# Small-level products, inverse products and column sums as 32-wide blocks in column tiles

## What was changed

The first five levels compute only the four 32x32 diagonal blocks of each 128-token block: a matmul for each, with 32 weight columns, that writes its own 32 output partitions. Their storage A and the new AqD are 32 columns wide, and the masks 16 columns for each level. Level 5 computes two blocks of 32 rows and 64 columns, and level 6 puts two token blocks on the two halves of the partitions. `mult_1` has four 32x32 matmuls in place of one of 128x128 weights. The column sums have four matmuls of 32 tokens in place of one of 128. ScalarE spreads AqD into AqT with four copies once in a head, and it takes level 6 out of PSUM with four copies in place of two.

```
-            A = hb("A", [P, SMALL, NB, P])
+            A = hb("A", [P, SMALL, NB, 32])
+            AqD = hb("AqD", [P, NB, 32])
...
-                        px64 = pX[0:64, :].rearrange("p (n k i) -> p n k i", n=NB, k=2)
-                        act.copy(A6[:, :, :], px64[:, :, 0, :])
-                        act.copy(AqT[0:64, :, 64:128], px64[:, :, 1, :]).then_inc(s_big, 1)
+                        px64 = pX[:, 0:HALF].rearrange("p (m k i) -> p m k i", m=NB // 2, k=2)
+                        for u in range(2):
+                            r = slice(64 * u, 64 * u + 64)
+                            act.copy(A6.rearrange("p (m u) i -> p m u i", u=2)[:, :, u, :], px64[r, :, 0, :])
+                            last = act.copy(AqT.rearrange("p (m u) i -> p m u i", u=2)[0:64, :, u, 64:128],
+                                            px64[r, :, 1, :])
+                        last.then_inc(s_big, 1)
...
                         rows(h, 0)
+                        act.wait_ge(s_ev, nth(s_ev, h, 6))
+                        for q in range(4):
+                            r = slice(32 * q, 32 * q + 32)
+                            last = act.copy(AqT[r, :, r], AqD[r, :, :])
+                        last.then_inc(s_spread, 1)
...
-                        for q in range(4):
-                            r = slice(32 * q, 32 * q + 32)
-                            last = dve.copy_predicated(AqT[r, :, r],
-                                                       masks[r, SMALL * 64:].unsqueeze(1).to_broadcast([32, NB, 32]),
-                                                       pW[r, HALF:HALF + NB * 32].rearrange("p (n i) -> p n i", n=NB))
-                        last.then_inc(s_ev, 1)
+                        dve.copy_predicated(AqD[:, :, :],
+                                            masks[:, SMALL * 16:].unsqueeze(1).to_broadcast([P, NB, 32]),
+                                            pW[:, HALF:HALF + NB * 32].rearrange("p (n i) -> p n i", n=NB))\
+                           .then_inc(s_ev, 1)
...
-                        ps = (pX, pW)[lv % 2].rearrange("p (n k m s) -> p n k m s", k=2, m=64 // s, s=s)
-                        m = mk[lv].rearrange("p (m s) -> p m s", s=s).unsqueeze(1).to_broadcast([P, NB, 64 // s, s])
+                        ps = (pX, pW)[lv % 2][:, 0:NB * 32].rearrange("p (n k m s) -> p n k m s", k=2, m=16 // s, s=s)
+                        m = mk[lv].rearrange("p (m s) -> p m s", s=s).unsqueeze(1).to_broadcast([P, NB, 16 // s, s])
                         to = [t.rearrange("p n (m u s) -> p n m u s", u=2, s=s)[:, :, :, 1, :]
-                              for t in (A[:, lv, :, :], AqT)]
+                              for t in (A[:, lv, :, :], AqD)]
...
+                    def column_sums(t, c0):
+
+                        for n in range(NB):
+                            for q in range(4):
+                                t0 = n * P + 32 * q
+                                last = pe.matmul(pW[32 * q:32 * q + 32, c0 + n:c0 + n + 1], t[:, t0:t0 + 32],
+                                                 ones[:, 0:1], start=True, stop=True)
+                        return last
...
-                        if lv < 7:
-                            rows = P if lv < 6 else 64
-                            mv_ = kq.rearrange("p k (m u s) -> p k m u s", u=2, s=s)
+                        mv_ = kq.rearrange("p k (m u s) -> p k m u s", u=2, s=s)
+                        if lv < SMALL:
                             for n in range(4 * part, 4 * part + 4):
-                                m0 = n * P // (2 * s)
-                                last = pe.matmul(ps[0:rows, n * P:(n + 1) * P], kq[:, 0, n * P:n * P + rows],
-                                                 mv_[:, :, m0:m0 + 64 // s, 1, :], start=True, stop=True)
+                                for q in range(4):
+                                    t0 = n * P + 32 * q
+                                    m0 = t0 // (2 * s)
+                                    last = pe.matmul(ps[32 * q:32 * q + 32, n * 32:(n + 1) * 32],
+                                                     kq[:, 0, t0:t0 + 32], mv_[:, :, m0:m0 + 16 // s, 1, :],
+                                                     start=True, stop=True)
+                        elif lv == 5:
+                            for n in range(4 * part, 4 * part + 4):
+                                for q in (0, 2):
+                                    t0 = n * P + 32 * q
+                                    last = pe.matmul(ps[32 * q:32 * q + 32, n * 64:(n + 1) * 64],
+                                                     kq[:, 0, t0:t0 + 32], mv_[:, :, t0 // 64, 1, :],
+                                                     start=True, stop=True)
+                        elif lv == 6:
+                            for n in range(4 * part, 4 * part + 4):
+                                p0, m = 64 * (n % 2), n // 2
+                                last = pe.matmul(ps[p0:p0 + 64, m * P:(m + 1) * P], kq[:, 0, n * P:n * P + 64],
+                                                 mv_[:, :, n, 1, :], start=True, stop=True)
...
                             if lv < SMALL:
-                                last = pe.matmul(pM1[:, n * 32:(n + 1) * 32], A[:, lv, n, :], X[:, n, :],
-                                                 start=True, stop=True)
+                                for q in range(4):
+                                    r = slice(32 * q, 32 * q + 32)
+                                    last = pe.matmul(pM1[r, n * 32:(n + 1) * 32], A[r, lv, n, :], X[r, n, :],
+                                                     start=True, stop=True)
...
-                        pe.wait_ge(s_ev, nth(s_ev, h, 6))
+                        pe.wait_ge(s_spread, nth(s_spread, h, 1))
...
-                        for m in range(NB):
-                            last = pe.matmul(pW[:, m:m + 1], sqz[:, m * P:(m + 1) * P], ones[:, 0:1],
-                                             start=True, stop=True)
-                        last.then_inc(s_ssz, 1)
+                        column_sums(sqz, 0).then_inc(s_ssz, 1)
```

More of the change, by code:

```diff
@@ L38, in shape_constants @@
     floats = np.concatenate([ident, ident32], axis=1)
-    masks = np.zeros((P, SMALL * 64 + 32), np.int32)
+    masks = np.zeros((P, SMALL * 16 + 32), np.int32)
     for lv in range(SMALL):
         s = 1 << lv
-        for c in range(64):
+        for c in range(16):
             i = (c // s) * 2 * s + s + c % s
             for j in range(P):
-                masks[j, lv * 64 + c] = int(j // (2 * s) == i // (2 * s) and j % (2 * s) < s)
-    masks[:, SMALL * 64:] = ident32.astype(np.int32)
+                masks[j, lv * 16 + c] = int((j % 32) // (2 * s) == i // (2 * s) and j % (2 * s) < s)
+    masks[:, SMALL * 16:] = ident32.astype(np.int32)
     return floats, masks
@@ L75, in build @@
         consts = sb("consts", [P, P + 32])
-        masks = sb("masks", [P, SMALL * 64 + 32], I32)
+        masks = sb("masks", [P, SMALL * 16 + 32], I32)
         ident, ident32 = consts[:, 0:P], consts[:, P:P + 32]
@@ L204, in build @@
             s_root, s_rms, s_qscaled = hsem("s_root", 2), hsem("s_rms", 1), hsem("s_qscaled", 8)
+            s_spread = hsem("s_spread", 1)
             s_zero = sem("s_zero")
@@ L318, in _ @@
                     pool.tensor_tensor(rstd[:, :], veps[:, :], halfs[:, 0, :], ALU.pow).then_inc(s_rstd, 1)
-                    for t in (A, AqT, XC):
+                    for t in (A, AqD, AqT, XC):
                         last = pool.memset(t, 0.0)
@@ L434, in body @@
                         act.wait_ge(s_A, nth(s_A, h, 7))
-                        pa = pW.rearrange("p (n k q i) -> p n k q i", n=NB, k=2, q=2)
+                        pa = pW[:, 0:HALF].rearrange("p (n k i) -> p n k i", n=NB, k=2)
                         for q in range(2):
                             r = slice(64 * q, 64 * q + 32)
-                            act.copy(A5[r, :, :], pa[r, :, 0, q, :])
-                            last = act.copy(AqT[r, :, 64 * q + 32:64 * q + 64], pa[r, :, 1, q, :])
+                            act.copy(A5[r, :, :], pa[r, :, 0, :])
+                            last = act.copy(AqT[r, :, 64 * q + 32:64 * q + 64], pa[r, :, 1, :])
                         last.then_inc(s_big, 1)
@@ L552, in _ @@
                     dve.wait_ge(s_zero, 1)
-                    mk = [masks[:, lv * 64:(lv + 1) * 64] for lv in range(SMALL)]
+                    mk = [masks[:, lv * 16:(lv + 1) * 16] for lv in range(SMALL)]
                     def fir(h, k, acc, ps, sh):
@@ L786, in project @@
                             last.then_inc(s_proj, 1)
+                    def column_sums(t, c0):
[5 more added lines that the diff above has]
+                        return last
                     def squares(h, k, t):
                         pe.wait_ge(s_sq, nth(s_sq, h, k + 1))
[L790 to L793, removed]
+                        column_sums(t, k * NB).then_inc(s_ss, 1)
```

## The computation

```
def step(S, inp):
    qt, kt, vt, gt, bt = inp
    S = S * jnp.exp(gt)[..., None]
    err = jnp.einsum('bhk,bhkv->bhv', kt, S)
    delta = bt[..., None] * (vt - err)
    S = S + kt[..., None] * delta[:, :, None, :]
    ot = jnp.einsum('bhk,bhkv->bhv', qt, S)
    return (S, ot)
q = _l2norm(q) * SCALE
k = _l2norm(k)
...
y = o * jax.nn.silu(gate)
y = y * jax.lax.rsqrt(jnp.mean(y * y, -1, keepdims=True) + EPS) * norm_w
return y.reshape(B, T, H * DV) @ Wo
```

## The kernel as it stood

| | |
|---|---|
| time, median of 3 | 1397.57 us |
| the profiled execution's span | 1394.7 us, 32226 instructions |
| TensorE matmul busy | 1272.9 us (91%) |
| TensorE weight load busy | 995.1 us (71%) |
| VectorE busy | 913.1 us (65%) |
| ScalarE busy | 426.8 us (31%) |
| GpSimd busy | 312.1 us (22%) |
| start of the first inverse product in three consecutive levels of one head | 603.27, 607.72, 612.17 us |
| scaling of the keys, VectorE, L587 | mean 1373 ns, 1.21 us in the middle levels |
| subtraction from X, VectorE, L636, and transpose, L638 | 0.42 us and 0.45 us |
| copy to M1, ScalarE, L432 | mean 373 ns |
| scaling of the queries, GpSimd, L339 | mean 1633 ns |

### Profiler output for the unedited kernel

The page is one execution under the profiler, slowest core; times in us unless marked ns, Lnnn a source line. Parts: engine busy times, 40 slices in busy tenths (PEclk is TensorE's granted clock), DMA queues, the critical chain, the costliest instruction groups (busy, mean ns, idle before and its releaser), DMA issues. The chain is left out here.

```text
span 1394.7 us, 32226 instructions
## 1 busy us (share of the span) xinstructions
PE 1272.9 (91%) x13028; PEld 995.1 (71%) x13028; DVE 913.1 (65%) x1298; ACT 426.8 (31%) x754; POOL 312.1 (22%) x190
## 2 busy tenths in 40 slices
PE   5659999999999999999999999999999999679998
PEld 4247787878787878787878786878686868544445
DVE  5895757575757575757575757675767676266663
ACT  1222333233233333333333323232323232033220
POOL 2021323131323222222222222323131313000000
PEclk9779999999999999999999999999999999689999
DMA  3063131313131313131313121312131210005551
GB/s 108 16 236 130 47 94 46 90 49 90 49 90 49 90 49 90 49 90 49 90 49 90 49 90 49 90 49 90 47 92 49 90 43 2 9 11 191 188 184 55
DMA packets 45046, 108.85 MB, mean 78 GB/s; under 512 B 7104, under 2 KB 20928, under 8 KB 45024
## 3 DMA queue, kind: packets, MB, share of 16 engines
q1 hardware_dynamic: 45024, 108.55, 25.1%
HBM read 103.16 MB, written 5.37 MB: 78 GB/s over the span
## 5 line engine op out<-in xcount | busy, mean ns | idle before, releaser
L339 POOL TENSOR_TENSOR KQ<-dec,Q 128x512 f32<-128x512 f32 x128 | 208.3, 1633 | 684.6 <-ACT Q L395 481.9
L587 DVE TENSOR_TENSOR KQ<-dec,K 128x1024 f32<-128x1024 f32 x128 | 175.7, 1373 | 3.4 <-PE pW L830 2.9
L830 PE MATMUL pW<-KQ 128*128 128x128 f32 x768 | 135.7, 336 | 33.2 <-DVE sse L571 31.6
L853 PE MATMUL pM<-X,A 128*128 128x32 f32 x1280 | 151.4, 272 | 6.4 <-DVE X L636 6.3
L853 PEld LDWEIGHTS pM<-X,A 128*128 128x128 f32 x1280 | 150.9, 193 | 8.2 <-issue 8.1
L647 DVE TENSOR_TENSOR R<-R,pM 64x512 f32<-64x512 f32 (+1 forms) x48 | 33.1, 690 | 173.1 <-PE pM L901 167.6
L830 PEld LDWEIGHTS pW<-KQ 128*128 128x128 f32 x768 | 119.3, 239 | 38.0 <-issue 36.5
L830 PE MATMUL pX<-KQ 128*128 128x128 f32 (+1 forms) x1024 | 142.2, 284 | 1.0 <-DVE KQ L587 0.2
L783 PE MATMUL pX<-hT,wh 128*128 128x512 f32 x256 | 129.0, 629 | 13.4 <-DVE K L563 11.2
L830 PEld LDWEIGHTS pX<-KQ 128*128 128x128 f32 (+1 forms) x1024 | 120.6, 179 | 4.3 <-issue 1.2
L427 ACT ACTIVATE R<-pM,kn 128x128 f32<-128x128 f32 x128 | 34.8, 383 | 238.2 <-PE pM L945 238.2
(11 more groups left out here) (214 smaller groups left out, 2186.4 us busy)
## 6 DMA issues: line engine op xcount, KB each, us to landing
dec<-decay_dram SPq DMA_DIRECT2D x128, 512.0 KB
cwb<-route_dram SPq DMA_DIRECT2D x32, 512.0 KB, 4.2
wh<-Wh_dram SPq DMA_DIRECT2D x16, 512.0 KB, 3.3
decay_dram<-dec SPq DMA_DIRECT2D x8, 512.0 KB, 7.0
w<-w_dram SPq DMA_DIRECT2D x64, 64.0 KB, 2.0
wo<-Wo_dram SPq DMA_DIRECT2D x16, 128.0 KB, 2.0
dec<-wmod_dram SPq DMA_DIRECT2D x1, 1536.0 KB, 6.4
x<-x_dram SPq DMA_DIRECT2D x1, 1024.0 KB, 9.1
```

Of the source, the lines that this page charges most:

```text
L339: pool.tensor_tensor(later(KQ[:, lv % 2, 1, :], s), later(dec[:, lv, :], s), later(Q[:, :], s), ALU.mult).then_inc(s_qscaled, 1)
L587: dve.tensor_tensor(KQ[:, lv % 2, 0, :], dec[:, lv, :], K[:, :], ALU.mult).then_inc(s_scaled, 1)
L830: last = pe.matmul(ps[0:rows, n * P:(n + 1) * P], kq[:, 0, n * P:n * P + rows], mv_[:, :, m0:m0 + 64 // s, 1, :], start=True, stop=True)
L853: last = pe.matmul(pM1[:, n * 32:(n + 1) * 32], A[:, lv, n, :], X[:, n, :], start=True, stop=True)
```

## Expected

TensorE was taken to bound the kernel in the head loop; savings of 10.7 us a head, less 1.5 for waits and clock, left 9.2 by 16 heads, 147 us, giving 1250 us, range 1205 to 1300.

## Timing with the edit

Change in run time: +9.2%.

The kernel takes 1529.84 us, the median of 4 runs (1515.56 to 1532.17), against 1398.02 us before in the same comparison. The ratio is 1.0919, with a 95% interval of 1.0869 to 1.0969: 9% slower, where 10.5% faster was forecast.

A forecast was written before the change was run, and what follows sets the result against it.

The forecast's parts named there:

- The price of the blocks: Small levels: 64 instructions of 32-wide blocks take about 0.75 us; inverse product 1.87 to 0.75, half level 0.9 to 0.38.
- own-key pick: Path to the next head: the four own-key picks fall from 1.77 to about 0.45 us.
- The step that failed: Small levels: TensorE's part falls from 4.45 to about 2.3 us, a level takes 3.0; 1.4 off in four levels, 5.8.
- the chain's part of the step: Small levels: inverse product, ScalarE copy, second product, subtraction and hand-overs take about 2.8 us, VectorE close; 3.0 taken.
- 1.5 us a head: Allowance against the gain: TensorE waits more and its clock falls, taking back 1.5 us of the 10.7 a head.
- its rival: Small levels: gaps hold 1.2 GHz, 5.3 us a level, about 1425 us; chance of slower by over 0.2%: 0.03.
- One term: Path to the next head, ending in the wait for the norms: shorter column sums and own-key picks save 2.4 us.
- The output norm's shorter sums: Path to the next head: the output norm's column sums fall from 1.84 to about 0.75 us.

## Looking back

### Why the forecast was wrong

**The main cause.** The change cuts TensorE's work into so many small instructions that the engine waits for the instructions themselves. A head has 1420 matmul instructions in place of 780, with as many weight loads. The code of the head loop no longer stays on the engine and is fetched again in every head: 207 instruction packets against 15, 13 of them in every turn of the loop. In the levels 256 of these small instructions are used up in less time than their successors take to come, so TensorE stands still in mid-stream for up to 4.9 us. The waits for issue (waits with no releaser in the profile) that the kernel after lists at its matmuls sum to 209 us; before, none were listed. 193.5 us of them are 112 stops in the middle of equal matmuls, and every one ends 1.15 to 1.62 us after an instruction packet has landed. That is more than the 132 us lost. As an estimate, a head takes 79.3 us on average, 12.8 of them waits for issue in the levels; without these it would take 66.5 us at the same low clock, against 70.2 before. So the stops, and not the lower clock alone, turn the gain into a loss, though part of such waits would turn into others. The proof by experiment: with half of the blocks' work left out and a loop as short as before, the kernel took 1231.91 us with 16 packets; the same kernel with less work still, but 288 instructions more in the loop, took 1312.32 us with 144 packets.

**The price of the blocks was right.** The forecast took 64 small instructions at about 0.75 us from neighbours of the same shape, and a half level's 32 at 0.38. After the change, at full clock, the column sums took 0.71 us, and a half level's products 0.45 us up to the start of the next group, or 0.61 with their tail. The own-key pick fell from 1.77 to 0.43 us.

**The step that failed** was the level: TensorE's part of it was to fall from 4.45 to about 2.3 us, and then the chain through ScalarE and VectorE was to set it at 3.0 us. The step added up how long the instructions run and never asked how many there are and where they come from. The inverse products of four consecutive levels began at 737.68, 743.32, 754.45 and 759.58 us, so 5.6, 11.1 and 5.1 us apart, and the stretch of all levels, on average over the heads, grew from 31.7 to 38.8 us instead of shrinking by 8. Where the code did fit, with half of the blocks left out, the chain's part of the step came out about right: a level took 3.2 to 3.4 us with TensorE waiting for VectorE, and the stretch 22.8 us. TensorE's 2.3 us with all blocks and the code on the engine was never seen.

**The clock added to the loss, and its cost was set too low.** The forecast gave it 1.5 us a head and named as its rival that gaps hold the clock at 1.2 GHz throughout the levels, 1425 us. That rival had the side right and part of the mechanism: the levels of the head looked at ran at a granted clock of 0.50, the lower of the two levels, 1.2 GHz, and the projections behind them took 27.9 us instead of 24.6 as they began at that level. What the rival lacked are the stops for code. The Trainium skill (TensorE: Matmul & The Clock Gate, Part 1) says that an engine that idles drops to 1.2 GHz. The traces fit: in the head looked at TensorE waited 5.27 us ahead of the level 1 products (2.15 us before the change), those already ran at the lower level (64 in 1.08 us, where the 64 own-key products of the same shape had taken 0.76), and the clock stayed there through all levels. It fell, then, before the first stop. What kept it down is not shown: with half of the blocks left out and no refetching the levels also ran at 0.63 on average, against 0.90 before the change, and that kernel was still 12% faster than before. And refetching costs without much help of the clock: with the new inverse product in three levels only, the clock was 0.914 and the kernel 4% slower.

**One term was mis-sized on its own.** The stretch from the output norm's sums to the level 1 products was to shrink by 2.4 us and shrank by 1.1 (13.9 to 12.8 us), about the pick's 1.3 us. The output norm's shorter sums gave almost nothing: VectorE, busy with the next head's convolution, took up their result 2.5 us after they began in the kernel before, and 2.4 us in the kernel after.

**Fetching alone is not the cause, its rate is.** The kernel before with TensorE's heads written out one after the other fetched 103 packets and was 0.75% slower. The kernel after in the same form was still at 1499.36 us, so that the loop's jump back explains about 30 us and not the rest. The blocks are short and the packets come slowly: about 126 small matmuls and their weight loads, one block, take some 2.5 us even at the lower clock, while the packets started 4 to 6 us apart in the levels.

**What stays open.** A loop of about 1660 instructions stayed on the engine and one of about 1918 did not. The Trainium skill (Runtime: NRT & Kernel Launch, Instruction fetch mechanics) gives room for 2048 and calls the crossing of a block mostly hidden; here a loop of 1918 did not stay, and the crossings were not hidden; the measurement decides. Why the limit lies lower was not tried, nor is it known why the packets start 4 to 6 us apart when one takes 1.0 to 1.4 us. How the excess divides between stops and clock was not separated, and the full change with a short loop was not run, so what it would be worth with all blocks is not known.

### What to carry to other kernels

Before replacing one matmul by four smaller ones, count the engine's instructions in the loop, not only their time: look at the count of packets on the instruction queue, and whether the loop adds to it in every turn. In this case small tiles paid (with half of the blocks) while the code stayed on the engine, and lost where a block of 256 instructions was used up faster than the packets came (4 to 6 us apart in the levels, where a level of four-way blocks uses a block and a half). A wait for issue in the middle of equal matmuls that ends about 1.4 us behind an instruction packet is the sign. A wait for issue at the start of a group is not: the kernel with half of the blocks had 34.5 us of those with no fetching. Look at the instruction queue before blaming the clock.

### What the runs showed of the hardware

- TensorE refetched the whole loop once it was too long, not the excess alone: 9 packets in a turn at about 1918 instructions (7.5 blocks of 256), 13 at 2910 (11.4 blocks), none in the turns at 1660. The same code without the loop took 11.2 packets a head in place of 13.
- TensorE went on 1.15 to 1.62 us, in the middle 1.4 us, after an instruction packet had landed (112 stops of the kernel after), and a packet itself took 1.0 to 1.4 us in the rows shown.
- More code can outweigh less work: 288 instructions a head more, at slightly less work, cost 80 us over 16 heads, 5 us a head.
